# Edge counting in a graph network: the adds on VectorE instead of GpSimd, rotating PSUM banks, a ring of eight one-hots, and every fourth source one-hot on ScalarE

**Profiler page.** One profiled execution on the slowest core, in us unless ns is written; L12 is line 12 of the kernel. 1 busy time (PEld: TensorE's weight loads), 2 busy tenths in 40 slices (PEclk: granted clock), 3 DMA queues, 4 the chain that ended last, 5 costly groups with the idle time before them and its releaser, 6 DMA issues.

```text
span 1547.6 us, 24940 instructions
## 1 busy us (share of the span) xinstructions
PE 1409.5 (91%) x9017; PEld 1253.4 (81%) x9017; DVE 733.5 (47%) x2057; ACT 428.5 (28%) x978; POOL 187.4 (12%) x143
## 2 busy tenths in 40 slices
PE   2778899999998999998789999999999988899997
PEld 2667757677678999988789999878999776888986
DVE  4988854234245322237972222348653143533432
ACT  0111155334241322213322333246441201111111
POOL 3221100000000000007720000025320010000000
PEclk9989999999999999996788999978557979899998
DMA  3000000000002566600006666100000100445552
GB/s 90 1 0 0 0 28 1 1 27 0 7 1 93 185 213 204 206 26 14 1 1 245 202 208 215 57 1 1 1 1 1 55 15 0 161 171 178 180 179 71
DMA packets 18580, 117.64 MB, mean 76 GB/s; under 512 B 2477, under 2 KB 3457, under 8 KB 7507
## 3 DMA queue, kind: packets, MB, share of 16 engines
q1 hardware_dynamic: 17024, 110.64, 20.7%
q0 software_dynamic: 1488, 6.08, 1.4%
HBM read 116.08 MB, written 0.64 MB: 75 GB/s over the span
## 4 chain that ended last, share of the span: by engine, by line
PE 68%; issue 14%; DVE 13%; ACT 2%; DMA 2%; POOL 1%; SPq 0%; DVEq 0%; POOLq 0%; ACTq 0%
PE PS L752 15%; PE PS L766 11%; PE PS L555 7%; PE PS L546 6%; PE PS L600 5%; PE PS L714 4%; PE PS L730 4%; PE PS L538 4%; PE PS L591 3%; DVE QT L1127 3%; DVE KT L1518 3%; PE PS L719 2%; DVE C L1185 2%; PE PS L582 2%; PE PS L632 1%
## 5 line engine op out<-in xcount | busy, mean ns | idle before, releaser
L752 PE MATMUL PS<-XB,WA 128*128 128x128 f32 (+1 forms) x1904 | 238.1, 284 | 2.7 <-ACT XB L995 1.3
L752 PEld LDWEIGHTS PS<-XB,WA 128*128 128x128 f32 (+1 forms) x1904 | 229.2, 191 | 13.8 <-issue 7.7
L546 PE MATMUL PS<-ident 128*128 128x128 f32 x1320 | 199.9, 311 | 1.7 <-ACT HT L1027 1.7
L546 PEld LDWEIGHTS PS<-ident 128*128 128x128 f32 x1320 | 184.2, 221 | 3.4 <-issue 2.2
L555 PE MATMUL PS<-QT,SG 125*125 125x313 f16 x800 | 127.0, 322 | 64.5 <-DVE QT L1127 62.4
L600 PE MATMUL PS<-VS,PT 125*125 125x64 f32 (+1 forms) x1200 | 179.8, 305 | 0.0
L600 PEld LDWEIGHTS PS<-VS,PT 125*125 125x125 f32 x1200 | 179.7, 234 | 0.0
L555 PEld LDWEIGHTS PS<-QT,SG 125*125 125x125 f16 x800 | 116.2, 149 | 75.1 <-DVE QT L1127 36.3
L766 PE MATMUL PS<-WB,HT 128*128 128x256 f32 x748 | 175.1, 384 | 0.0
L766 PEld LDWEIGHTS PS<-WB,HT 128*128 128x128 f32 x748 | 136.8, 190 | 21.5 <-issue 5.6
L1010 ACT ACTIVATE HT<-PS,WA 128x128 f32<-128x128 f32 x272 | 85.1, 365 | 163.9 <-PE PS L752 163.8
(11 more groups left out here) (276 smaller groups left out, 1711.9 us busy)
## 6 DMA issues: line engine op xcount, KB each, us to landing
WB<-in_l_w SPq DMA_DIRECT2D x34, 1024.0 KB
WA<-in_l_w SPq DMA_DIRECT2D x17, 1364.0 KB, 5.7
WA<-in_l_w SPq DMA_DIRECT2D x17, 1030.0 KB, 4.9
WA<-in_l_w SPq DMA_DIRECT2D x17, 1028.0 KB, 5.0
WB<-in_l_w SPq DMA_DIRECT2D x17, 640.0 KB
GQK<-in_l_wqk POOLq DMA_DIRECT2D x3, 512.0 KB, 4.1
GVS<-in_l_wvs POOLq DMA_DIRECT2D x3, 512.0 KB, 4.8
rows<-in_rows POOLq DMA_DIRECT2D x1, 1511.7 KB, 10.8
```

Source lines behind the costliest of these rows:

```text
L546: pe.matmul(bank, ident[:, :], ident[:, :], start=True, stop=True)
L752: last = pe.matmul(HB[j % 2][0:w, k * SLOTS:(k + 1) * SLOTS], WA[s][:, f * n1 + at:f * n1 + at + w], XB[:, s, f, :], start=(f == 0), stop= ...
```

**Old kernel.**

| what | value |
|---|---|
| time, median of 3 runs | 1549.16 us (1548.82 to 1560.59) |
| the profiled execution: span | 1547.6 us |
| busy: PE, PE weight loads, VectorE, ScalarE, GpSimd | 1409.5, 1253.4, 733.5, 428.5, 187.4 us |
| the 800 matmuls of the counting (line 555), busy and idle before them | 127.0 us, 64.5 us, of this 62.4 behind VectorE's source one-hot |
| edge indices landed; `x` landed | 4.31 us; 19.1 us |
| first one-hot; first matmul | 28.26 us; 29.05 us |
| GpSimd's five adds to `C` in the loop | 34.3 us, 6.87 us each |
| VectorE's two splits of a group (lines 1119, 1120) | 1.13 and 1.12 us |
| granted TensorE clock, 60 to 75 us; 75 to 90 us | 1.00; 0.77 |

**Reference program.**

```python
edge_index = jnp.stack([src, dst])
x = x + _L0_gnn_ref(_layernorm(x, axis=-1), edge_index, ...)
...
# inside the first graph layer
score = jnp.einsum('ehd,ehd->eh', q[dst], k[src]) / np.sqrt(Dh)
m = jax.ops.segment_max(score, dst, num_segments=N)
ex = jnp.exp(score - m[dst])
denom = jax.ops.segment_sum(ex, dst, num_segments=N)
out = jax.ops.segment_sum((ex / denom[dst])[:, :, None] * v[src], dst, num_segments=N)
```

**Change tried.**

- The ring of one-hots has eight slots instead of four, in memory of the expert weights that is not yet used; a slot is now 626 and 314 elements wide instead of 625 and 313.
- For every fourth block ScalarE makes the source one-hot, as relu(value - value * |iota - source|), in two instructions. VectorE makes the other three, and all of the destinations.
- The five PSUM tiles of a group take the next five of eight banks; ScalarE copies a tile as soon as its last matmul is done.
- The split fields are added to `C` by VectorE, straight from the integers, in three parts between one-hots of the next group; ScalarE's conversion and GpSimd's add are gone. The last group is added in one piece, as before.
- The first layer norm moves into the loop, behind block 20 of the first group.
- The node numbers (`iota_n`) are the first thing on GpSimd, and the loops are unrolled on VectorE, ScalarE and TensorE. Eight filler matmuls behind the loop go away.

```diff
-RING = 4
+RING = 8
+SHARE = 4
+WIDE, LOWS = N + 1, HALF + 1
...
+        NEG_LO, NEG_VAL = [KT[0:R, 0, k * BLOCKS:(k + 1) * BLOCKS] for k in range(2)]
+        APART = KT[0:R, 1, 0:LOWS].bitcast(F16).rearrange("p (b n) -> p b n", n=LOWS)
...
-        OHD = SG[0:R, :, :].bitcast(F16).rearrange("p a (b n) -> p (a b) n", n=N)
-        OHS = QT[0:R, :, :].rearrange("p c n -> p (c n)")[:, 0:RING * HALF // 2].bitcast(F16)\
-            .rearrange("p (b n) -> p b n", n=HALF)
+        OHD = WA[0][0:R, 0:RING * WIDE // 2].bitcast(F16).rearrange("p (b n) -> p b n", n=WIDE)
+        OHS = WB[0][0:R, 0:RING * LOWS // 2].bitcast(F16).rearrange("p (b n) -> p b n", n=LOWS)
...
+            pool.iota(iota_n[:, :], [[1, N + 1]], base=1, channel_multiplier=0, allow_small_or_imprecise_dtypes=True)\
+                .then_inc(iota_ready, 1)
...
+            pool.memset(C[:, :, :], 0.0).then_inc(cleared, 1)
             layer_weights(0)
-            pool.wait_ge(consts, 5)
+            pool.wait_ge(consts, 4)
             ln_power("l0g")
-            pool.memset(VS[:, :, 0:HALF], 0.0).then_inc(converted, 1)
-            pool.memset(C[:, :, :], 0.0).then_inc(counted, 1)
-            with pool.Fori(0, GROUPS) as g:
-                pool.wait_ge(counted, g + 1)
-                pool.wait_ge(converted, g + 2)
-                nc.gpsimd.tensor_tensor(C[:, :, :], C[:, :, :], LNC2[:, :, :], ALU.add).then_inc(counted, 1)
-            pool.wait_ge(counted, GROUPS + 1)
...
-            with pe.Fori(0, GROUPS) as g:
+            for g in range(GROUPS):
                 for b in range(GROUP):
-                    pe.wait_ge(onehot_ready, g * GROUP + (b + 1))
+                    pe.wait_ge(onehot_ready, g * GROUP + b + 1)
+                    if b % SHARE == SHARE - 1:
+                        pe.wait_ge(act_onehot, (g * GROUP + b) // SHARE + 1)
                     for t in range(T):
-                        if b == 0:
-                            pe.wait_ge(counts_free, g * T + (t + 1))
-                        last = pe.matmul(PS[0:R, t, 0:HALF], OHD[:, b % RING, t * R:(t + 1) * R],
-                                         OHS[:, b % RING, :], start=(b == 0), stop=(b == GROUP - 1))
+                        k = g * T + t
+                        if b == 0 and k >= 8:
+
+                            pe.wait_ge(counts_free, k - 7)
+                        last = pe.matmul(PS[0:R, k % 8, 0:HALF], OHD[:, b % RING, t * R:(t + 1) * R],
+                                         OHS[:, b % RING, 0:HALF], start=(b == 0), stop=(b == GROUP - 1))
+                        if b == GROUP - 1 and t < T - 1:
+                            last.then_inc(tile_counted, 1)
                     last.then_inc(onehot_free, 1)
-            pe.wait_ge(consts, 5)
-            keep_warm(PS[:, 7, 0:128], 8)
-            pe.wait_ge(counts_free, T * GROUPS + T)
+            pe.wait_ge(consts, 4)
+            pe.wait_ge(counts_free, T * GROUPS)
...
+            def sources(k):
+
+                j = k // SHARE
+                act.wait_ge(onehot_free, k + 1)
+                act.activation(APART[:, j % 2, :], iota_n[0:R, 0:LOWS], ACT.Abs, bias=NEG_LO[:, k:k + 1]).then_inc(apart, 1)
+                act.wait_ge(apart, j + 1)
+                act.activation(OHS[:, k % RING, :], APART[:, j % 2, :], ACT.Relu, bias=src_val[:, k:k + 1],
+                               scale=NEG_VAL[:, k:k + 1]).then_inc(act_onehot, 1)
+
+            act.wait_ge(edges_ready, 1)
+            act.wait_ge(iota_ready, 1)
+            for k in range(SHARE - 1, BLOCKS, SHARE):
+                sources(k)
+                g = k // GROUP - 1
+                if k % GROUP == SHARE - 1 and g >= 0 or k == BLOCKS - 1:
+                    g = GROUPS - 1 if k == BLOCKS - 1 else g
+                    if g >= 1:
+                        act.wait_ge(fields_out, 2 * g)
+                    for t in range(T):
+                        if t < T - 1:
+                            act.wait_ge(tile_counted, (T - 1) * g + t + 1)
+                        else:
+                            act.wait_ge(onehot_free, GROUP * (g + 1) + RING)
+                        act.activation(CI[:, t, :], PS[0:R, (g * T + t) % 8, 0:HALF], ACT.Copy).then_inc(counts_free, 1)
+
             act.wait_ge(in_small, 64)
             own.step(act.activation(bq8[:, :], vcol("bq", 0, 6), ACT.Copy, scale=0.125))
-            with act.Fori(0, GROUPS) as g:
-                act.wait_ge(fields_out, 2 * g + 2)
-                act.wait_ge(counted, g + 1)
-                act.activation(LNC2[:, :, :], FIELDS, ACT.Copy).then_inc(converted, 1)
-                act.wait_ge(onehot_free, g * GROUP + (GROUP + RING))
-                for t in range(T):
-                    act.activation(CI[:, t, :], PS[0:R, t, 0:HALF], ACT.Copy).then_inc(counts_free, 1)
...
+            own.step(v.tensor_scalar(NEG_LO, src_lo, -1.0, None, ALU.mult))
+            own.step(v.tensor_scalar(NEG_VAL, src_val, -1.0, None, ALU.mult))
...
-            dve.wait_ge(in_x, 16)
-            normalise("l0g", X, Z)
-
-            def unpack():
-
-                return (v.tensor_scalar(FIELDS[:, :, 0:HALF], CI, 2 ** FIELD - 1, None, ALU.bitwise_and),
-                        v.tensor_scalar(FIELDS[:, :, HALF:2 * HALF], CI, FIELD, None, ALU.logical_shift_right))
-
-            with dve.Fori(0, GROUPS) as g:
+            def unpack(g):
+
+                dve.wait_ge(counts_free, g * T + T)
+                v.tensor_scalar(FIELDS[:, :, 0:HALF], CI, 2 ** FIELD - 1, None, ALU.bitwise_and).then_inc(fields_out, 1)
+                v.tensor_scalar(FIELDS[:, :, HALF:2 * HALF], CI, FIELD, None, ALU.logical_shift_right)\
+                 .then_inc(fields_out, 1)
+
+            def accumulate(g, tiles):
+
+                dve.wait_ge(fields_out, 2 * g + 2)
+                return v.tensor_tensor(C[:, tiles, :], C[:, tiles, :], FIELDS[:, tiles, :], ALU.add)
+
+            for g in range(GROUPS):
                 for b in range(GROUP):
-                    dve.wait_ge(onehot_free, g * GROUP + (b + 1))
-                    v.tensor_scalar(OHD[:, b % RING, :], iota_n[0:R, 0:N], dst_f[:, bass.ds(g * GROUP + b, 1)], None,
-                                    ALU.is_equal)
-                    v.tensor_scalar(OHS[:, b % RING, :], iota_n[0:R, 0:HALF], src_lo[:, bass.ds(g * GROUP + b, 1)],
-                                    src_val[:, bass.ds(g * GROUP + b, 1)], ALU.is_equal, ALU.mult)\
+                    k = g * GROUP + b
+                    dve.wait_ge(onehot_free, k + 1)
+                    if b % SHARE < SHARE - 1:
+                        v.tensor_scalar(OHS[:, b % RING, :], iota_n[0:R, 0:LOWS], src_lo[:, k:k + 1], src_val[:, k:k + 1],
+                                        ALU.is_equal, ALU.mult)
+                    v.tensor_scalar(OHD[:, b % RING, :], iota_n[0:R, 0:WIDE], dst_f[:, k:k + 1], None, ALU.is_equal)\
                      .then_inc(onehot_ready, 1)
-                    if b == 2 * RING:
-
-                        dve.wait_ge(counts_free, g * T + T)
-                        dve.wait_ge(converted, g + 1)
-                        for field in unpack():
-                            field.then_inc(fields_out, 1)
-            dve.wait_ge(counts_free, GROUPS * T + T)
-            dve.wait_ge(converted, GROUPS + 1)
-            for field in unpack():
-                own.step(field)
-            dve.wait_ge(counted, GROUPS + 1)
-            own.wait()
-            v.tensor_tensor(C[:, :, :], C[:, :, :], FIELDS, ALU.add).then_inc(count_all, 1)
+                    if g == 0 and b == 20:
+
+                        dve.wait_ge(in_x, 16)
+                        normalise("l0g", X, Z)
+                    if g >= 1:
+                        if b == 10:
+                            unpack(g - 1)
+                            dve.wait_ge(cleared, 1)
+                        if b in (16, 21, 26):
+                            if g >= 2 or b > 16:
+                                own.wait()
+                            lo = (b - 16) // 5 * 2
+                            own.step(accumulate(g - 1, slice(lo, min(lo + 2, T))))
+            unpack(GROUPS - 1)
+            own.wait()
+            accumulate(GROUPS - 1, slice(0, T)).then_inc(count_all, 1)
```

More of the change, by code:

```diff
@@ L238, in graph_network @@
         fields_out = sem("fields_out")
-        converted = sem("converted")
-        counted = sem("counted")
+        iota_ready = sem("iota_ready")
+        edges_ready = sem("edges_ready")
+        apart = sem("apart")
+        act_onehot = sem("act_onehot")
+        cleared = sem("cleared")
+        tile_counted = sem("tile_counted")
         count_all = sem("count_all")
@@ L409, in _ @@
             pool.dma_start(b2[:, :, :], a["b2"]).then_inc(in_small, 16)
-            pool.iota(iota_n[:, :], [[1, N + 1]], base=1, channel_multiplier=0, allow_small_or_imprecise_dtypes=True)\
-                .then_inc(consts, 1)
             pool.iota(iota8[:, :, :], [[0, T], [1, EXPERTS]], base=0, channel_multiplier=0,
@@ L1082, in _ @@
```

(7 more changed lines are left out.)

**Effect.** The kernel now needs 4.7% less time.

The changed kernel takes 1479.12 us (median of 4 runs, 1476.2 to 1481.39) against 1549.11 us before (median of 4). The ratio is 0.9531 with a 95% interval of 0.9485 to 0.9578.

The account below looks back on a forecast made before the run. VectorE was taken to set the loop's pace: from 7 us, 120 us of its work plus 4 us of cold clock and waits end the loop near 131 instead of 191.6, so 1549 - 60 = 1489 us, 8 times in 10 between 1481 and 1500.

Parts of the forecast that it names:

- GpSimd's add: Counting loop before: once a group a one-hot of 6.87 us stood behind it, TensorE running dry, then at a lower clock.
- The start: Start of the counting loop: with preparation it begins near 7 us instead of 28.3, saving 21 us.
- The layer norm roughly hidden by eight slots: Inside the counting loop: the norm adds about 5 us on VectorE, roughly hidden by eight slots, 5.6 us of matmuls.
- VectorE sets the pace with 120 us: Counting loop: VectorE's one-hots (92 us), four adds, four pairs of splits and layer norm together take 120 us.
- Nearly level: Counting loop: TensorE with 112 us and VectorE with 120 us need almost the same time.
- TensorE 0.70 us a block: Counting matmuls: about 0.70 us a block at full clock, so 112 us for 160 blocks.
- The sum: Whole kernel: the loop ends near 131 us instead of 191.6, so 1549 - 60 = 1489 us.
- The allowance of 4 us: Counting loop: 4 us added for a cold TensorE clock at the start and small waits.
- About 1 us of filler: Tail behind the loop: unchanged but for about 1 us of filler.
- Slower through half clock: Counting loop: unevenly fed TensorE at half clock, 1.4 us a block, giving 1589 us; slower by over 1% had chance 0.02.

**Why the prediction was right in direction and too cautious in size.**

**What moved the time.** The counting loop was held up by VectorE's pauses, above all by GpSimd's add, as the prediction had it: five times a one-hot of 0.36 us took 6.9 us beside the 6.87 us add, TensorE stood still for 5.86 us each time, and the granted clock fell to 0.50 behind it. Moving the adds from GpSimd to VectorE, which also drops ScalarE's conversion ahead of them, and changing nothing else ended the loop 33.7 us earlier and took the kernel to 1516.15 us. That is the largest part of the measured 71.8 us (the loop's end, the beginning of the last bank copies, came at 119.79 us instead of 191.59). In the finished kernel four such adds put back cost 13.5 us, half as much each, as TensorE then stands still for 2.7 to 2.9 us behind each.

**The rest.** The other parts were each undone alone in the changed kernel: a ring of four costs 17.4 us at the loop's end, the norm ahead of the loop 14.7, all source one-hots on VectorE 9.0, fixed banks 3.8. They don't add up, since each covers for others: with four slots, the bank copies come late as well, and without an early start the loop has no gap from the norm.

**The start: right.** The prediction had the loop start near 7 us instead of 28.3. The first matmul came at 6.95 us instead of 29.05. The last 3 us of this are worth little: with fixed banks the clearing of `C` caught the very first one-hot and the first matmul came at 9.70 us, yet TensorE went on behind the norm at 26.95 us, as in the changed kernel (26.99).

**The layer norm roughly hidden by eight slots: right.** TensorE stood still for 1.40 us behind it. With the norm ahead of the loop TensorE had no gap at all, and still the loop ended 14.7 us later.

**"VectorE sets the pace with 120 us": this step failed.** It took 0.67 us a block for VectorE's own pitch, read where it made one-hots in an unbroken row. In the trace before (start us, us, engine, line, operation), such a row, and one right behind the split of a group, where slots were free:

```profile
188.66 0.36 DVE L1127 TENSOR_SCALAR QT<-iota_n,PT 125x313 f16<-125x313 f16 x1
189.04 0.38 DVE L1125 TENSOR_SCALAR SG<-iota_n,PT 125x625 f16<-125x625 f16 x1
...
69.71 0.37 DVE L1125 TENSOR_SCALAR SG<-iota_n,PT 125x625 f16<-125x625 f16 x1
70.00 0.35 DVE L1127 TENSOR_SCALAR QT<-iota_n,PT 125x313 f16<-125x313 f16 x1
70.27 0.38 DVE L1125 TENSOR_SCALAR SG<-iota_n,PT 125x625 f16<-125x625 f16 x1
```

The unbroken row was paced by TensorE, whose five matmuls of 0.134 us are just those 0.67 us: VectorE had filled the ring and waited for a slot before every block. The trace shows a wait that short not as idle time but as a longer distance between instructions (0.38 instead of 0.27 us behind a source one-hot). VectorE's own pitch is that of the second row: 0.29 and 0.27 us, or 0.565 us a block. With every source one-hot on VectorE the loop's end, worked out from 0.565 us, was expected at 129 us and came at 128.76; by 0.67 us that kernel would have taken 1502 us or more instead of 1483.35. So the changed loop's one-hots cost VectorE about 79 us (worked out from 0.29 and 0.27 us) and not 92, and it was busy for 108.4 us in all, not 120. "Nearly level" was right, and more so than forecast: behind the norm a group takes 21.4 us on either engine. But TensorE had no gap there, and the loop's length is TensorE's work and what held it up before.

**"TensorE 0.70 us a block": mis-sized.** It was taken from nine blocks in 7.02 us, less an estimated 1.3 us of waiting, and that would even give 0.64. Undisturbed, 691 matmuls took 92.71 us, 0.67 us a block: 107 us for the loop instead of 112. In the nine blocks the wait was then about 1.0 us.

**The sum.** The loop was to take 124 us from 7 to 131 (120 of VectorE's work and 4 for a cold clock and small waits); it took 112.8. Of these, 107.1 are 800 matmuls at full pace. The rest is 5.7 us: 2.4 us until the second block, whose one-hot was held for 2.83 us by GpSimd's clearing of `C`; 2.2 us for slow first matmuls (100 from 10.03 us on took 15.56 us, at full pace 13.4); 1.4 us behind the norm; and about 0.5 us off again, as the last copies begin before the last four matmuls. The allowance of 4 us was thus 1.7 too small. VectorE's pitch made the forecast 8 us too long (120 instead of TensorE's 112), TensorE's block another 5. So the loop ended 11 us earlier than forecast, and 1489 us became 1479.

**"About 1 us of filler": no gain.** The filler matmuls behind the loop had run beside ScalarE's last copies. From the beginning of those copies to the first score matmul it is 28.95 us, before 28.96. The forecast names this 1 us but doesn't count it: 191.6 less 131 is 60.6, taken as 60.

**Slower through half clock: didn't happen.** Over the changed loop the granted clock was 1.00. It was 1.00 over the loop as well with nothing changed but the adds moved off GpSimd, so the low clock before (0.89 on average over the loop) came with the dry stretches behind those adds, and went with them.

**What to carry to other kernels.**

A pitch read from a stretch in which a producer is ahead is the pace of its consumer; read it where the ring has just been emptied, or the forecast takes one engine's limit for the other's. An operation that is long on GpSimd and off the critical path can still stop VectorE for its full length (here 6.9 us), so look for short instructions that once in a while take as long as a GpSimd one beside them. When two engines share a loop, work out what a group costs each: here 21.4 us on both, so by these figures a faster VectorE or a faster TensorE alone would bring nothing more (no run tried it). Size a ring by the longest pause of the producer, divided by the time that the consumer needs for a slot, and look too at what else waits for a slot to come free on the engine that empties the banks.

**What the runs showed of the hardware that was not expected.**

- The first matmuls are slow although the granted clock reads 1.00. In the changed kernel, stretches (bounds, length, busy time and instructions of PE, PE weight loads, VectorE, ScalarE, GpSimd; granted clock, DMA share, GB/s):

```profile
10.00:12.00 2.00, 1.97 (x8) 1.74 (x9) 2.00 (x8) 0.00 (x0) 0.95 (x2) 1.00 0.94 202
...
14.00:16.00 2.00, 2.00 (x16) 1.99 (x15) 1.85 (x7) 1.21 (x2) 0.00 (x0) 1.00 1.03 247
```

  From 10 to 14 us the matmuls are 0.26 us apart, the pace that other stretches show at a reading of 0.50, and 0.134 us from 14.3 us on. With the norm ahead of the loop it was the same from 27 to 29 us, 0.26 us apart at a reading of 1.00, with no DMA beside them. The reading seems not to hold for an engine that has not worked yet.

- A dry stretch doesn't always cost the clock. Behind the four of 2.70 to 2.87 us (the changed kernel with the adds back on GpSimd) the next 160 matmuls took 21.65 and 21.64 us after the first two, as long as the first 160, behind the norm's gap of 1.39 us (21.59), and the granted clock was 1.00 after the fourth; after the third it fell to 0.50. Stretches of that kernel after the second and the third (columns as above):

```profile
75.70:78.00 2.30, 2.27 (x17) 2.27 (x18) 2.30 (x9) 0.01 (x1) 0.00 (x0) 1.00 0.00 0
...
102.00:104.00 2.00, 2.00 (x9) 1.76 (x8) 2.00 (x8) 0.74 (x2) 0.00 (x0) 0.50 0.00 0
```

- GpSimd's clearing of `C`, which only writes, held a VectorE one-hot as its add did: 2.90 us beside 2.83 us.
